# One kernel of two attentions and two expert layers: order and copies in the first attention, direct additions in the first expert layer, four banks for the maxima of the second attention

**Trace summary.** How to read it: one execution, slowest core, us unless ns; L and a number is a source line. 1 busy time by engine, 2 the same in 40 slices (tenths; PEclk the granted TensorE clock), 3 DMA queues, 4 the chain that set the end, 5 groups by cost and what they waited for, 6 DMA issues and landing times.

```text
span 393.5 us, 5951 instructions
## 1 busy us (share of the span) xinstructions
PE 325.2 (83%) x2027; PEld 161.8 (41%) x2027; DVE 246.2 (63%) x634; ACT 182.8 (46%) x358; POOL 171.4 (44%) x191
## 2 busy tenths in 40 slices
PE   1988997658899999999889968999999986057992
PEld 0333433334333333567445433333335344015881
DVE  5896875954677777252568883346667576503773
ACT  2355863835666666410718312054445602006991
POOL 4713762954655855599004421012224220520465
PEclk9998996758999999999969978599999999559999
DMA  8910000400000000003000000002312100144010
GB/s 246 275 29 0 2 1 1 173 0 2 2 2 2 2 1 2 2 1 109 0 2 0 0 2 1 1 1 60 104 56 56 54 2 0 54 129 127 23 33 4
DMA packets 13742, 15.35 MB, mean 39 GB/s; under 512 B 2944, under 2 KB 10123, under 8 KB 13584
## 3 DMA queue, kind: packets, MB, share of 16 engines
q1 hardware_dynamic: 12848, 13.38, 11.8%
q0 software_dynamic: 864, 1.58, 1.2%
HBM read 13.28 MB, written 4.01 MB: 44 GB/s over the span
## 4 chain that ended last, share of the span: by engine, by line
PE 54%; DVE 15%; POOL 12%; ACT 8%; issue 8%; DMA 2%; POOLq 0%; ACTq 0%; DVEq 0%
PE ps L614 7%; PE ps L1560 6%; POOL el L542 6%; PE ps L451 4%; PE ps L1446 4%; PE ps L1460 2%; PE ps L623 2%; PE ps L602 2%; PE ps L351 2%; PE ps L1631 2%; PE ps L1617 2%; PE ps L648 2%; PE ps L632 2%; PE ps L643 2%; PE ps L653 2%
## 5 line engine op out<-in xcount | busy, mean ns | idle before, releaser
L542 POOL TENSOR_TENSOR el<-e,eh 128x512 f16<-128x512 f32 x40 | 45.8, 1160 | 37.0 <-ACT eh L532 36.9
L728 DVE TENSOR_REDUCE qT<-ps 128x2 f32<-128x308 f32 x64 | 27.5, 471 | 30.3 <-PE ps L614 30.3
L1274 POOL TENSOR_TENSOR big<-stage,big 128x512 f16<-128x512 f32 x16 | 18.6, 1182 | 61.1 <-ACT big L1408 61.1
L529 ACT ACTIVATE e<-ps 128x512 f32<-128x512 f32 x40 | 24.0, 601 | 32.1 <-PE ps L396 25.7
L351 PE MATMUL ps<-ident 128*128 128x512 f16 x76 | 23.8, 448 | 17.9 <-issue 13.4
L614 PE MATMUL ps<-kT,big 64*128 64x308 f32 x128 | 32.5, 516 | 2.6 <-DVE qT L728 2.6
L554 DVE TENSOR_REDUCE mx<-ps 128x2 f16<-128x308 f32 x64 | 27.8, 479 | 4.3 <-PE ps L382 3.2
L1290 POOL DMA_INDIRECT out<-work,ids_i x15 | 16.8, 1118 | 26.5 <-DVE work L1160 19.6
L614 PEld LDWEIGHTS ps<-kT,big 64*128 64x128 f32 x128 | 14.7, 204 | 27.3 <-DVE qT L728 20.0
L1560 PE MATMUL ps<-big,work 128*128 128x512 f16 x96 | 23.8, 411 | 1.8 <-DVE work L1056 1.8
L1446 PE MATMUL ps<-stage,ctxT 128*128 128x512 f32 x48 | 24.4, 651 | 1.0 <-DVE work L1025 0.7
(11 more groups left out here) (254 smaller groups left out, 717.4 us busy)
## 6 DMA issues: line engine op xcount, KB each, us to landing
stage<-w_in SPq DMA_DIRECT2D x16, 256.0 KB, 2.9
sorted_tokens<-unused_in SPq DMA_DIRECT2D x1, 1927.5 KB, 13.6
stage<-wdown_in SPq DMA_DIRECT2D x1, 1024.0 KB, 4.8
work<-sorted_tokens SPq DMA_DIRECT2D x3, 258.0 KB, 4.8
work<-sorted_tokens SPq DMA_DIRECT2D x3, 256.0 KB, 4.0
stage<-wk_in SPq DMA_DIRECT2D x1, 512.0 KB, 3.8
pay<-x_in SPq DMA_DIRECT2D x1, 512.0 KB, 7.3
stage<-wv_in SPq DMA_DIRECT2D x1, 512.0 KB, 8.1
```

The lines of the kernel that those rows point to most:

```text
L529: act.activation(e32[:, slot, :], ps[:, s_bank(i), :], ACT.Exp).then_inc(s_e, 1)
L542: pool.tensor_tensor(el[:, g % 2, slot, :], e32[:, slot, :], eh[:, g % 2, slot, :], ALU.subtract).then_inc(s_el, 1)
L728: dve.tensor_reduce(mx1[:, g % 2, t, 2 * u:2 * u + 2], ps[:, 6 + u, 0:2 * M].rearrange("p (j m) -> p j m", j=2), AX.X, ALU.max, negate=Tru ...
```

**Timings so far.**

| what | value |
|---|---|
| median of 3 runs | 396.68 us (396.54 to 396.99) |
| the profiled execution: time, span | 395.36 us, 393.5 us |
| busy PE, DVE, ACT, POOL | 325.2, 246.2, 182.8, 171.4 us |
| mean granted PE clock of the span | 0.907 of full speed |
| 104 to 150 us (first attention): PE busy, clock | 42.79 of 46.00 us, 1.00 |
| 198 to 226 us (MoE 0's expert products): PE, DVE busy, clock | 27.61, 21.59 of 28.00 us, 0.89 |
| 235 to 254 us (second attention, ahead of its loop): PE, DVE busy, clock | 17.11, 7.76 of 19.00 us, 0.68 |
| 254 to 320 us (second attention's loop): PE busy, clock | 64.47 of 66.00 us, 0.99 |

**Task.**

```python
# 1. attention over 154 context tokens, 16 heads of 64, layer norm of queries and keys per head
attn = softmax(einsum("bhnd,bhmd->bhnm", ln(q), ln(k)) * 64 ** -0.5)
x = x + tanh(g_xattn[0]) * (einsum("bhnm,bhmd->bhnd", attn, v) @ Wo + bo)
# 2. MoE 0: every token goes through all 8 experts, weighted by its two best gates, capacity 160
gates = softmax(xf @ w_router.T)
hidden = silu(xf @ w_gate.T)                                  # 1024 x 256
for e in range(8):
    y = y + combine[:, e:e + 1] * (hidden @ w_down[e].T)
x = x + tanh(g_ffn[0]) * y
# 3. attention over exponential feature maps: z = x_head @ fm_w.T + fm_b; features = [exp(z), exp(-z)], 16 heads of 16
attn = softmax(einsum("nqhd,nkhd->nhqk", fq, fk) / sqrt(128))
x = x + tanh(g_xattn[1]) * (einsum("nhql,nlhd->nqhd", attn, fv) @ fc_w.T + fc_b)
# 4. MoE 1: each token through the one expert that its router picks, gelu
```

**Patch.** In the first attention PE's order within a group is changed: half of the weighted values comes before the last scores and the other half right after them, and the next queries' first half moves ahead of the last scores. ACT and DVE trade halves of the copies of the queries; PE and ACT start the attention's first groups on fewer waits. In MoE 0 the router and part of the second attention's features move ahead of the hidden layer, `silu` and its parts are made in halves of 512 tokens, and each expert's output is multiplied and added in one DVE instruction, in two running sums (`x` and `part`) that POOL adds at the end of the tile; DVE takes the statistics tile by tile. In the second attention the first eight tiles of scores for the maxima take two pairs of banks in turn instead of one, with one filler product of PE behind each tile.

```diff
@@ attention_pe: scores_for_max, queries_in, the loop @@
                 if j == 0:
-                    pe.wait_ge(s_qea, g + 1)
+                    pe.wait_ge(s_qed, g + 1)
                 if j == 2:
-                    pe.wait_ge(s_qed, g + 1)
+                    pe.wait_ge(s_qea, g + 1)
...
                 if g and half:
-                    pe.wait_ge(s_qea, g + 1)
+                    pe.wait_ge(s_qed, g + 1)
                 elif g:
-                    pe.wait_ge(s_qed, g)
+                    pe.wait_ge(s_qea, g)
...
                 if it == 0:
+                    pe.wait_ge(s_qn, 2 * T)
                     pe.wait_ge(s_mt, 1)
                     busy(pe, 2, 8)
...
                 if behind:
                     summed(it - 1)
+                    times_values(it - 1, 0)
                 if now:
                     scores(it, 3)
                 if behind:
-                    times_values(it - 1, 0)
+                    times_values(it - 1, 1)
+                if it + 2 < GT:
+                    queries_in(it + 2, 0)
                 if now:
                     scores(it, 4)
                 if it + 2 < GT:
-                    queries_in(it + 2, 0)
-                if behind:
-                    times_values(it - 1, 1)
-                if it + 2 < GT:
+                    scores_for_max(it + 2, 0)
                     queries_in(it + 2, 1)
-                    scores_for_max(it + 2, 0)
@@ queries_out, attention_act, attention_dve, and PE ahead of attention_pe @@
-            if half == 0:
+            if half == 1:
                 eng.activation(dst, o, ACT.Copy).then_inc(s_qea, 1)
             else:
                 eng.tensor_copy(dst, o).then_inc(s_qed, 1)
...
-            act.wait_ge(s_kl, GT)
             for it in groups():
+                if it == 0:
+                    act.wait_ge(s_kl, GT)
...
-                    queries_out(act, it + 2, 0)
+                    queries_out(act, it + 2, 1)
...
-                    queries_out(dve, it + 2, 1)
+                    queries_out(dve, it + 2, 0)
...
-            pe.wait_ge(s_qn, 2 * T)
+            pe.wait_ge(s_qn, 2 * T - 2)
             pe.wait_ge(s_kf, GT)
@@ features_pe and features_dve: the maxima of the second attention @@
+        def max_bank(n, u):
+            return u if n in (0, 2, 4, 6) else 6 + u
+        def max_bank_read(n, u):
+            return 2 * (n - (2 if n < 2 * TB else 1)) + u + 1
...
-                    if g or t:
-                        pe.wait_ge(s_mxb, 2 * (TB * g + t - 1) + u + 1)
+                    if g or t >= 2:
+                        pe.wait_ge(s_mxb, max_bank_read(TB * g + t, u))
...
-                    pe.matmul(ps[:, 6 + u, 0:2 * M], qT1[lo:hi, g, t * P:t * P + P], kb[lo:hi, g, 2 * u:2 * u + 2, 0:M],
+                    pe.matmul(ps[:, max_bank(TB * g + t, u), 0:2 * M], qT1[lo:hi, g, t * P:t * P + P], kb[lo:hi, g, 2 * u:2 * u + 2, 0:M],
...
             def scores(g):
                 pe.wait_ge(s_mdb[g % 2], 64 * (g // 2 + 1))
+                if g == 0:
+                    pe.wait_ge(s_mxb, 2 * 6 + 2)
...
                 for t in range(TB):
                     scores_for_max(g, t)
+                    busy(pe, 2, 1)
@@ gates_dve, and DVE in MoE 0 @@
-            if meanwhile:
-                meanwhile()
...
                 last = dve.max(g8[:, 0, t, :], gt[:, GA, t, :])
+            if beside_max:
+                beside_max()
...
                 last = dve.max_index(gi[:, t, :], g8[:, 0, t, :], gt[:, GA, t, :])
+            if beside_index:
+                beside_index()
...
-            def hidden_lo(c):
-                dve.wait_ge(s_h0, c + 1)
-                dve.tensor_tensor(hh0[:, c, 1, :], hs[:, c, :], hh0[:, c, 0, :], ALU.subtract).then_inc(s_l0, 1)
-
-            hidden_lo(0)
-            gates_dve(dve, 0, link, lambda: hidden_lo(1))
+            def hidden_lo(u):
+                for c in range(2):
+                    dve.wait_ge(s_h0, 2 * u + c + 1)
+                    dve.tensor_tensor(hh0[:, c, 1, u * N:u * N + N], hs[:, c, u * N:u * N + N],
+                                      hh0[:, c, 0, u * N:u * N + N], ALU.subtract).then_inc(s_l0, 1)
+
+            gates_dve(dve, 0, link, lambda: hidden_lo(0), lambda: hidden_lo(1))
...
             for t in range(T):
-                dve.wait_ge(s_y0, t + 1)
-                if t >= 2 and t - 2 not in DVE_TILES:
-                    dve.wait_ge(s_x0, x0_count(t - 2))
-                dve.tensor_tensor(yw[:, t % 2], ps[:, 2 * (t % 2):2 * (t % 2) + 2, :].rearrange("p a (e d) -> p (a e) d", d=D),
-                                  bc(gt[:, CO, t, :], [P, E0, D], 2), ALU.mult).then_inc(s_yw, 1)
-                if t in DVE_TILES:
-                    dve.wait_ge(s_yw, t + 1)
-                    link(dve.tensor_reduce(obo[:, 1, :], yw[:, t % 2].rearrange("p e d -> p d e"), AX.X, ALU.add))
-                    link(dve.tensor_tensor(x[:, t, :], x[:, t, :], obo[:, 1, :], ALU.add))
+                for u in range(2):
+                    dve.wait_ge(s_y0, 2 * t + u + 1)
+                    y = ps[:, 2 * (t % 2) + u, :].rearrange("p (e d) -> p e d", d=D)
+                    weight = [gt[:, CO, t, 4 * u + e:4 * u + e + 1] for e in range(4)]
+                    if u:
+                        after(even)
+                    even = counted(dve.scalar_tensor_tensor(out=x[:, t, :], in0=y[:, 0], scalar=weight[0], in1=x[:, t, :],
+                                                            op0=ALU.mult, op1=ALU.add))
+                    if u:
+                        dve.wait_ge(s_yw, 2 * t + 1)
+                        odd = counted(dve.scalar_tensor_tensor(out=part[:, t % 2], in0=y[:, 1], scalar=weight[1],
+                                                               in1=part[:, t % 2], op0=ALU.mult, op1=ALU.add))
+                    else:
+                        if t >= 2:
+                            dve.wait_ge(s_x0, t - 1)
+                        odd = counted(dve.tensor_scalar(part[:, t % 2], y[:, 1], weight[1], None, ALU.mult))
+                    after(even)
+                    even = counted(dve.scalar_tensor_tensor(out=x[:, t, :], in0=y[:, 2], scalar=weight[2], in1=x[:, t, :],
+                                                            op0=ALU.mult, op1=ALU.add))
+                    after(odd)
+                    dve.scalar_tensor_tensor(out=part[:, t % 2], in0=y[:, 3], scalar=weight[3], in1=part[:, t % 2],
+                                             op0=ALU.mult, op1=ALU.add).then_inc(s_yw, 1)
+                if t >= 1:
+                    dve.wait_ge(s_x0, t)
+                    measured[t - 1] = counted(dve.bn_stats(st[:, t - 1, :], x[:, t - 1, :]))
+                if t >= 2:
+                    after(measured[t - 2])
+                    dve.bn_aggr(mv[:, t - 2, :], st[:, t - 2, :])
...
-            statistics_of(range(T), True)
+            after(even)
+            dve.wait_ge(s_yw, 2 * T)
+            link(dve.tensor_tensor(x[:, T - 1, :], x[:, T - 1, :], part[:, (T - 1) % 2], ALU.add))
+            measured[T - 1] = counted(dve.bn_stats(st[:, T - 1, :], x[:, T - 1, :]))
+            after(measured[T - 1])
+            for t in (T - 2, T - 1):
+                last = dve.bn_aggr(mv[:, t, :], st[:, t, :])
+            last.then_inc(s_mv, 1)
@@ POOL in MoE 0 @@
-            for t in range(T):
-                if t in DVE_TILES:
-                    continue
-                pool.wait_ge(s_yw, t + 1)
-                for half in (4, 2, 1):
-                    link(pool.tensor_tensor(yw[:, t % 2, 0:half, :], yw[:, t % 2, 0:half, :],
-                                            yw[:, t % 2, half:2 * half, :], ALU.add))
-                pool.tensor_tensor(x[:, t, :], x[:, t, :], yw[:, t % 2, 0, :], ALU.add).then_inc(s_x0, 1)
+            for t in range(T - 1):
+                pool.wait_ge(s_yw, 2 * t + 2)
+                pool.tensor_tensor(x[:, t, :], x[:, t, :], part[:, t % 2], ALU.add).then_inc(s_x0, 1)
@@ ACT in MoE 0 @@
+            gates_act(act, 0)
             act.preload_act_table(ACT.Silu)
-            for c in range(2):
-                act.wait_ge(s_hp, c + 1)
-                act.activation(hs[:, c, :], ps[:, 2 * c:2 * c + 2, :].rearrange("p a b -> p (a b)"), ACT.Silu,
-                               scale=1.0 / WS).then_inc(s_hs, 1)
-                act.wait_ge(s_hs, c + 1)
-                act.activation(hh0[:, c, 0, :], hs[:, c, :], ACT.Copy).then_inc(s_h0, 1)
+            for u in range(2):
+                for c in range(2):
+                    n = 2 * u + c
+                    act.wait_ge(s_hp, n + 1)
+                    act.activation(hs[:, c, u * N:u * N + N], ps[:, n, :], ACT.Silu, scale=1.0 / WS).then_inc(s_hs, 1)
+                    act.wait_ge(s_hs, n + 1)
+                    act.activation(hh0[:, c, 0, u * N:u * N + N], hs[:, c, u * N:u * N + N], ACT.Copy).then_inc(s_h0, 1)
             act.preload_act_table_set("natural_log_exp_and_others")
-            gates_act(act, 0)
```

(99 more changed lines are left out.)

**Forecast.** The prediction took all three changed places to stand on the path, since the steps follow one another. Gains of 2.4 and 0.4, 5.2 and 4.6 us sum to 12.6; it forecast 384.5 us, range 380.5 to 390.5.

**Effect.** Run time went down by 4.0%.

The changed kernel takes 381.15 us (378.94 to 382.12, 4 runs) beside 396.75 us (396.54 to 396.99) for the kernel before: a ratio of 0.9599, 95% interval 0.9557 to 0.9641, or 15.6 us less.

A forecast was written before the change was run, and what follows sets the result against it.

The forecast's parts named there:

- the three places: First attention, MoE 0 and the second attention's start, each said to stand on the path; gains summing to 12.6 us.
- First attention, 2.8 us forecast: First scores near 80.4 us instead of 82.8, PE then filled: 2.4 us reach the end, plus 0.4 from the loop.
- 0.4 from the loop: First attention's loop: the new order moves little, taken as 0.4 us.
- MoE 0, 5.2 us forecast: First expert layer: statistics complete at 225.6 to 227 us instead of 231.78, a gain of about 5.2 us.
- the gate weights come 2.9 us earlier: Head of MoE 0: halved activations save some 1.7 us, moved features about as much again; gate weights near 203.5 us.
- 2.55 us a tile: MoE 0 behind the gate weights: DVE sets the pace, eight additions and the statistics per tile, 20.4 us for eight tiles.
- 0.28 for an addition: MoE 0: a fused DVE addition of 128 columns takes about 0.31 us, or 0.28 where two overlap.
- 1.0 us of caution: MoE 0: the forecast gave the end as 225.6 to 227 us and took a gain of about 5.2 us.
- Second attention's maxima, 4.6 us forecast: Second attention's start: with four banks, eight tiles take 7.6 us, first scores near 248.3 us, a gain of 4.6 us.
- 0.95 us a tile: Second attention's first eight tiles of maxima: pace with four banks and the filler, about 0.95 us each.
- The strongest way in which it could have ended slower: MoE 0: dependent additions at 0.55 us each, eight tiles 38 us, layer ends 11 us later, kernel about 400 us; slower 0.05.

**Why the forecast came out right, and which of its steps did not.**

The forecast was 384.5 us, a gain of 12.2; measured were 381.15 us, a gain of 15.6, and 14.1 in the profiled spans. **The main cause of the gain is two stretches in which one engine waited for another. At the start of the second attention PE and DVE took turns on one pair of banks: 13.13 us from the first maxima's product to the first scores, 8.63 with two pairs. In MoE 0 all waited for DVE behind the last expert product, where it still had to weight and add up: 5.94 us to the complete statistics, 2.32 now that the eight expert outputs are added as they are weighted.** The latter is 3.6 of the 5.0 us gained behind the gate weights; the other 1.4 come from products that no longer stand on PE there. The rest is 1.9 us at the first attention and 2.6 us that PE's clock gave back in stretches whose work is the same.

That the total fell so near is partly luck: the three places brought 11.2 us of the 12.6 that the forecast added up for them, and the clock's 2.6 us, which it did not count, more than made up for that.

- **First attention, 2.8 us forecast, 1.9 measured.** The forecast took 2.4 us from the start, with PE filled from there on, and 0.4 from the loop. The first product for maxima does come 2.7 us earlier (80.14 against 82.80), but the first scores only 1.57 earlier, because the eight fillers ahead of them (products whose results nobody reads) ran at half clock for longer (3.58 us against 2.72). With this part alone undone the attention took 105.4 us, with it 103.3 to 104.0. The loop's new order was not tried by itself.
- **MoE 0, 5.2 us forecast, 4.76 measured, but one step failed.** The step was that the gate weights come 2.9 us earlier: halved activations start the first expert product some 1.7 us earlier, in spite of the router ahead of them, and the features moved off the stretch behind the first tile save about as much again. That product came 2.85 us later behind the end of the attention (17.61 us against 14.76), and the weights were ready after 22.98 us instead of 22.73. PE now reaches the product straight from the router, the products for the second attention's values, the hidden layer and the key features, and much of this ran at the lower clock: the router took 3.52 us at a granted clock of 0.50, where behind the hidden layer it had taken 1.85 at 1.00, and the hidden layer 4.60 us instead of 2.76. Four profiled kernels share this head, and their weights follow the router: ready after 20.39 us where it took 2.20, after 22.08 where it took 3.16, after 22.98 and 22.94 where it took 3.52 and 3.55; three with the old head have 22.54 to 22.73. So the head brought between 2.3 us and nothing, by the clock, and what sets the clock there stays open. What the moved features save, 1.4 us, came behind the weights and not ahead of them.
- **The additions made that up.** The forecast had 22.1 us from the weights to the statistics, with 2.55 us a tile; the trace shows 20.41, with 2.33 a tile (eight starts 0.26 us apart, and the statistics), so 0.28 for an addition was slightly too long. The Trainium skill, "Vector Engine (DVE) Microarchitecture Reference", section 5.2 on measured stream behaviour, gives 1.0417 ns a column and about 75 ns an instruction; an estimate by it is 0.21 us for 128 columns. The trace's 0.26 us, with a PSUM source and a weight per partition, is longer, and the measurement decides. With the additions alone, and the old head of the layer, the stretch behind the weights fell from 25.4 to 21.75 us; the features moved off PE gave the remaining 1.3 us. The near hit of the layer is thus luck in part: weights 3.1 us later than forecast, 1.7 us less behind them, and 1.0 us of caution, as the forecast's own terms end at 225.6 us, a gain of 6.2, of which it took 5.2.
- **Second attention's maxima, 4.6 us forecast, 4.5 measured.** The forecast took all of the time before for turns of PE and DVE. But the turns were 1.35 us a tile in the first four tiles and 1.96 in the others, where the granted clock had fallen to 0.50; so an estimate from these rows is that some 2.4 of the 4.5 us (4 x 0.61) are the clock's. With one pair of banks put back, and no fillers, the clock fell only in the last two tiles, and the stretch took 11.89 us; with two pairs and no fillers it took 7.88, so the second pair is worth 4.0 us there. In the profiled kernels with two pairs it did not fall there. The new pace was forecast as 0.95 us a tile and is 1.04; without the filler behind each tile it was about 0.85 (6.77 us for eight tiles' products), and the clock stayed up: the filler costs 0.75 us (8.63 against 7.88) and brings nothing.
- **What the forecast left out: PE's clock, 2.6 us.** The layer norm and query features ahead of the maxima took 6.61 us and not 7.95, at a granted clock of 1.00 and not 0.58; the loop behind them took 67.27 us and not 68.53, of which 0.95 are first scores at full clock (1.14 us against 2.09). Two edits show where most of this comes from. With MoE 0 put back alone, its long DVE tail returned, the clock there was 0.77, and the stretch took 7.38 us: 0.77 of the 1.34. With the single pair of banks put back, the clock fell in the last tiles, the first scores took 2.09 us and the loop 68.96. The granted clock has its two levels in the expert products: twelve took 5.30 us at 0.50 (0.44 each) and 2.75 at 1.00 (0.23). The Trainium skill, "TensorE: Matmul & The Clock Gate", section "Wait — 56ns, not 53.3ns?", has 427 and 216 ns for 512 columns at 1.2 and 2.4 GHz; the traces agree within 0.02 us.

The strongest way in which it could have ended slower, additions of 0.55 us each, did not come: they start 0.26 us apart.

**What to carry to other kernels.**

Where two engines take turns on one pair of PSUM banks, both rows of the trace name the other engine as releaser, and a tile costs more than either engine needs: here 1.35 us at full clock, and 0.85 with a second pair and no filler. A sum over several PSUM blocks can be made as weighted additions into two alternating accumulators (here eight starts 0.26 us apart) instead of one wide multiplication, a reduction and an addition behind it (1.22, 1.93 and 0.29 us); what that saved here stood at the end, where the next layer norm waits. When work is moved ahead of a critical product, price it at PE's lower clock too, and compare stretches cut at the same instructions, since the median also carries what the clock did elsewhere.

**What had not been expected of the hardware.**

In code that no kernel here changes, the projections ahead of the first attention, the granted clock from 30 to 50 us was 0.91 in one profiled run and 0.57 in another (mostly the upper of its two levels, and mostly the lower), and the stretch took 78.2 and 83.2 us. PE was busy in both, 17.08 and 18.65 of 20 us. In the stretch of the early router PE was busy 7.08 of 7.30 us at a granted clock of 0.56. In these runs the profile's busy share alone did not tell whether the clock stayed up.
